# Queries projected in groups of four batches from raw transposed x, context loads in rings of six

## The chip, the cores and the metric

One core of one Trainium2 chip runs the kernel. Times are microseconds (us) on the device; the metric is the time of one execution. Engines are named TensorE (PE; PEld is its weight loads), VectorE (DVE), ScalarE (ACT), GpSimd (POOL) and SyncE (SP), whose queue issues all loads and stores here.

## The reference

Sixteen batches of x (112 rows of 256) attend to sixteen contexts (375 rows of 256); a feed-forward product with ternary weights follows.

```
q = layernorm(x) @ Wq.T + bq        # per batch, 112 x 256
k = ctx @ Wk.T + bk;  v = ctx @ Wv.T + bv
x = x + softmax(q @ k.T) @ v        # scores 112 x 375, not scaled
xn = layernorm(layernorm(x)) * gamma + beta
xq = round(xn / s) * s              # s = max(|xn|) / 127 over ALL batches
wq = alpha * sign(w) * (|w| > delta)
x = x + xq @ wq.T
```

The maximum over all batches splits the work: no feed-forward product can start before the last batch is normalised.

## The kernel before, in words

`Wq` and `Wk` are multiplied once (`qk`), so that scores are `(xn qk + bias) ctx^T`; `bk` falls out of the softmax. To keep accuracy at the fast type fp32r, each operand is split in a part `_hi` (a cast) and a part `_lo` (what the cast lost), and a product is three: hi*hi, hi*lo, lo*hi.

The order of every engine is written out by hand, and semaphores tie them together. The unit is the tick `t`. In tick `t`, TensorE does: transposes of `probs(t)`; `scores(t+1)`; in every second tick the projection of the queries of a pair of batches into `ps_q_t` (L386, 12 matmuls of 224 columns); `attend(t-1)` into `ps_att` (L399); the transposes of `xn(t+4)` (L406) and of `z(t-3)` (L417); the product of `probs_t` with `ctx_sb` into `ps_o_t` (L426). The end of that product ends the tick. Ticks 4 to 9 or 11 stand in a loop over pairs of ticks, the others are written out.

VectorE makes in a tick `o_t_lo` (L735), the normalised `xn` (L657), statistics of x (L666, L670), the negative maximum of the scores (L687), the normalised `z` (L650), the residual (L761) and its statistics (L725, L729), in every second tick two `q_t_lo` (L641), `y_max` (L784) and `xn_t_lo` (L634). ScalarE: `o_t_hi` (L561), `probs_t` (L564), two `y_t` of one batch (L553), `q_t_hi` (L539), the exponentials (L546), `xn_t_hi` (L532) and `ctx_t_hi` (L526). GpSimd: the reciprocal root of the variance for x (L307, L309), `xbv` = x + bv (L313), the same root for the residual (L320, L322), and `ctx_t_lo` (L296).

The context comes twice: `ctx_t` (transposed, 128 x 750 per batch) for scores, `ctx` for the last product, in three tiles of 125 rows, one after the other in the columns of `ctx_sb`. Both have two buffers: SyncE waits for `ctx_t_lo_ready` or `o_t_in_psum` of an earlier batch before it issues a load, in the order x(0:2), wqk, x(2:6), ctx_t(0), ctx_t(1), wvf, ctx(0), x(6:10), ctx_t(2), bv, ctx(1), ctx_t(3), x(10:16), and then ctx_t and ctx in turn.

After the last batch comes the tail: the maximum of all `y_max` (L499 to L501, L834), rounding of y on three engines, the ternary product and the stores (L505 to L518, L852, L270).

The weights' product, its parts and the first ticks (-6 to 0) are the opening.

## Time and profile before

| | us |
|---|---|
| median of 3 runs (114.92, 117.42, 119.48) | 117.42 |
| profiled execution, its span | 114.2 |

| engine | busy us | share of the span | instructions |
|---|---|---|---|
| TensorE, matmul | 98.7 | 86% | 713 |
| VectorE | 89.5 | 78% | 237 |
| ScalarE | 62.2 | 54% | 160 |
| GpSimd | 67.9 | 59% | 116 |

The busy shares are means over parts of the span with different limits, so they are read by stretch. The mean granted clock of TensorE is 0.968 of 2.4 GHz. Names such as `ps_o_t` are those of the program; a tile's buffer numbers are left out. `x1_sb` shows in the profile as `x_sb`.

### The profile page before, as it was taken

The numbers are of one execution on the slowest core, as the hardware profiler recorded it, in microseconds if no ns is written. First come the engines' busy times: TensorE is split into PE (matmuls) and PEld (weight loads), VectorE is DVE, ScalarE is ACT, GpSimd is POOL, SyncE is SP. The second block draws the span as 40 slices with busy tenths as digits, with TensorE's granted clock in tenths as the row PEclk, the third lists the DMA queues.
The fourth block names the chain that finished last, engine by engine and source line by source line (L and its number), as shares of the span: only waits on it lengthen the run. The fifth ranks groups of instructions, "written<-read, shape, count | busy, mean of one in ns | idle before, by whom it ended". The sixth has DMA issues, their size and how long they took to land.

```text
span 114.2 us, 2489 instructions
## 1 busy us (share of the span) xinstructions
PE 98.7 (86%) x713; PEld 90.0 (79%) x713; DVE 89.5 (78%) x237; ACT 62.2 (54%) x160; POOL 67.9 (59%) x116
## 2 busy tenths in 40 slices
PE   6886879619999999998998998998999999999940
PEld 6766579418999899897997997987989998878520
DVE  0447983618989999999999999999788878669830
ACT  4034675443418185783965868483885575427320
POOL 3222840825698594788688877959869543207440
PEclk9999999985599999999999999999999999999999
DMA  4999699554425354434535354464522230000785
GB/s 104 273 315 297 159 224 269 155 177 157 143 105 159 107 195 148 153 89 186 170 136 171 138 172 135 137 200 143 164 111 85 85 120 0 0 6 0 229 251 162
DMA packets 8600, 17.23 MB, mean 151 GB/s; under 512 B 592, under 2 KB 4288, under 8 KB 8592
## 3 DMA queue, kind: packets, MB, share of 16 engines
q1 hardware_dynamic: 8592, 17.13, 49.4%
q8 instruction: 4, 0.07, 0.2%
q14 instruction: 4, 0.03, 0.1%
HBM read 15.29 MB, written 1.84 MB: 150 GB/s over the span
## 4 chain that ended last, share of the span: by engine, by line
DVE 27%; PE 27%; issue 15%; DMA 15%; POOL 6%; ACT 3%; DVEq 2%; POOLq 1%; SPq 1%; ACTq 0%
PE ps_o_t L426 9%; DMA ctx_t_sb<-ctx_t 8%; DMA x_sb<-x 7%; PE ps_scores L366 4%; DVE z L650 4%; PE ps_att L399 4%; DVE q_t_lo L641 3%; DVE x_sb L761 3%; DVE stats L725 3%; DVE xn L657 2%; DVE stats L666 2%; DVE neg_max L687 2%; PE ps_scores L433 2%; PE ps_probs_t L354 2%; POOL rstd L322 2%
## 5 line engine op out<-in xcount | busy, mean ns | idle before, releaser
L296 POOL TENSOR_TENSOR ctx_t_lo<-ctx_t_sb,ctx_t_hi 128x750 fp32r<-128x750 f32 x15 | 24.8, 1650 | 5.4 <-ACT ctx_t_hi L526 5.4
L426 PE MATMUL ps_o_t<-probs_t,ctx_sb 125*128 125x112 f32 x192 | 25.5, 285 | 0.3 <-issue 0.3
L426 PEld LDWEIGHTS ps_o_t<-probs_t,ctx_sb 125*128 125x128 f32 x192 | 23.9, 200 | 0.7 <-issue 0.7
L526 ACT CAST ctx_t_hi<-ctx_t_sb 128x750 fp32r<-128x750 f32 x16 | 13.2, 826 | 7.5 <-DMA ctx_t_sb<-ctx_t 7.5
L650 DVE TENSOR_SCALAR z<-x_sb,mv,rstd 112x256 f32<-112x256 f32 (+1 forms) x16 | 15.2, 949 | 1.1 <-issue 1.0
L546 ACT ACTIVATE probs<-ps_scores,neg_max 112x375 f32<-112x375 f32 x16 | 9.2, 574 | 12.4 <-DVE neg_max L687 12.4
L553 ACT ACTIVATE y_t<-ps_z_t,wvf_sb,gamma_n 128x112 f32 (+1 forms) x31 | 12.3, 454 | 3.5 <-PE ps_z_t L417 2.7
L313 POOL TENSOR_TENSOR xbv<-x_sb,bv_all 112x256 f32<-112x256 f32 x16 | 13.3, 834 | 0.0
L657 DVE TENSOR_SCALAR xn<-x_sb,mv,rstd 112x256 f32<-112x256 f32 (+1 forms) x16 | 11.9, 743 | 1.3 <-POOL rstd L309 1.2
L307 POOL TENSOR_TENSOR ve<-mv,eps 112x1 f32<-112x1 f32 x16 | 3.6, 227 | 15.4 <-DVE mv L670 15.4
L539 ACT ACTIVATE q_t_hi<-ps_q_t,qk_b 128x224 fp32r<-128x224 f32 x15 | 5.9, 443 | 9.3 <-PE ps_q_t L386 9.3
L320 POOL TENSOR_TENSOR ve<-mv,eps 112x1 f32<-112x1 f32 x16 | 3.1, 194 | 12.5 <-DVE mv L729 12.5
L366 PE MATMUL ps_scores<-ctx_t_hi,q_t_hi 128*112 128x376 f32 x32 | 9.7, 386 | 0.5 <-ACT q_t_hi L539 0.5
L666 DVE BATCH_NORM_STATS2 stats<-x_sb 112x6 f32<-112x256 f32 (+1 forms) x16 | 6.7, 418 | 4.2 <-DMA x_sb<-x 4.2
L309 POOL TENSOR_TENSOR rstd<-ve,minus_half 112x1 f32<-112x1 f32 x16 | 9.2, 576 | 1.3
L322 POOL TENSOR_TENSOR rstd<-ve,minus_half 112x1 f32<-112x1 f32 x16 | 9.2, 575 | 1.3
L354 PE MATMUL ps_probs_t<-ident,probs 112*125 112x112 f32 x48 | 8.6, 289 | 1.6 <-ACT probs L546 1.6
L735 DVE TENSOR_TENSOR o_t_lo<-ps_o_t,o_t_hi 128x224 fp32r<-128x224 f32 x16 | 6.1, 379 | 4.8 <-ACT o_t_hi L561 4.5
L399 PE MATMUL ps_att<-wv_hi,o_t_hi 128*112 128x256 f32 x32 | 6.9, 298 | 2.7 <-ACT o_t_hi L561 2.6
L687 DVE TENSOR_REDUCE neg_max<-ps_scores 112x1 f32<-112x375 f32 x16 | 8.5, 534 | 0.6 <-PE ps_scores L366 0.5
L354 PEld LDWEIGHTS ps_probs_t<-ident,probs 112*125 112x125 f32 x48 | 6.8, 197 | 2.4 <-ACT probs L546 2.1
L366 PE MATMUL ps_scores<-ctx_t_lo,q_t_hi 128*112 128x376 f32 x32 | 8.3, 343 | 0.0
(142 smaller groups left out, 234.8 us busy)
## 6 DMA issues: line engine op xcount, KB each, us to landing
ctx_t_sb<-ctx_t SPq DMA_DIRECT2D x16, 375.0 KB, 4.8
ctx_sb<-ctx SPq DMA_DIRECT2D x16, 375.0 KB
out<-out_sb SPq DMA_DIRECT2D x7, 224.0 KB, 2.6
x_sb<-x SPq DMA_DIRECT2D x2, 448.0 KB, 10.3
x_sb<-x SPq DMA_DIRECT2D x1, 672.0 KB, 10.9
wvf_sb<-wvf SPq DMA_DIRECT2D x1, 514.0 KB, 11.1
wqk_sb<-wqk SPq DMA_DIRECT2D x1, 513.0 KB, 4.2
x_sb<-x SPq DMA_DIRECT2D x1, 224.0 KB, 2.7
```

The lines of the kernel that those rows point to most:

```text
L296: nc.gpsimd.tensor_tensor(ctx_t_lo[:, par, :, 0:SK], ctx_t_sb[:, par, :].rearrange("p (k t) -> p k t", k=KD), ctx_t_hi[:, par, :, 0:SK].bi ...
L313: nc.gpsimd.tensor_tensor(xbv[:, par, :], xb(t), bv_all[:, :], ALU.add).then_inc(xbv_ready, 1)
L322: nc.gpsimd.tensor_tensor(rstd2[:, p:p + 1], ve2[:, p:p + 1], minus_half[:, :], ALU.pow).then_inc(rstd2_ready, 1)
L354: last = nc.tensor.transpose(ps_probs_t[0:TP, j * SQ:(j + 1) * SQ], probs[:, par, j * TP:(j + 1) * TP], ident[0:SQ, 0:SQ])
L366: last = nc.tensor.matmul(ps_scores[other][0:SQ, 0:SKE], q[:, k, other, :], c[:, other, k, :], start=(i == 0 and k == 0), stop=(i == 2 and ...
L399: last = nc.tensor.matmul(ps_att[0:SQ, 0:D], o[:, k * SQ:(k + 1) * SQ], w[:, k, :], start=(i == 0 and k == 0), stop=(i == 2 and k == KD - 1))
L426: last = nc.tensor.matmul(ps_o_t[:, m * SQ:(m + 1) * SQ], ctx_sb[:, par, j, m * P:(m + 1) * P], probs_t[:, par, j, :], start=(j == 0), sto ...
L526: nc.scalar.copy(ctx_t_hi[:, other, :, 0:SK], ctx_t_sb[:, other, :].rearrange("p (k t) -> p k t", k=KD))\
L553: last = nc.scalar.activation(y_cols(b, k), ps_z_t[:, k * SQ:(k + 1) * SQ], ACT.Identity, bias=beta[:, k:k + 1], scale=gamma_n[:, k:k + 1])
L650: nc.vector.tensor_scalar(z[:, par, :], x1b(b), mv2[:, par, 0:1], rstd2[:, par:par + 1], ALU.subtract, ALU.mult).then_inc(z_ready, 1)
L657: nc.vector.tensor_scalar(xn[:, other, :], xb(t + 5), mv1[:, other, 0:1], rstd1[:, other:other + 1], ALU.subtract, ALU.mult).then_inc(xn_r ...
L687: nc.vector.tensor_reduce(neg_max[:, other:other + 1], ps_scores[other][0:SQ, 0:SK], AX.X, ALU.max, negate=True).then_inc(neg_max_ready, 1)
```

## The change

- x is also loaded transposed (`x_t`, 128 x 2 x 1792). Queries are projected from that raw x: `x_t_hi` (ScalarE) and `x_t_lo` (GpSimd), in groups of batches 0-1, 2-5, 6-9, 10-13, 14-15, with matmuls of up to 448 columns in two banks. `xn`, its transposes and `xn_t_hi/lo` are gone.
- The layer norm is folded in: the mean by centring `Wq` (`wq_c`), the factor by multiplying the scores with `rstd1` (`scale_scores`, which gives the extremum as its accumulator and writes `scaled` in SBUF), and the bias, which must not be scaled, by one more matmul with K = 3 of `qb_rows` with rows of the standard deviation. Those rows come from `group_std` on GpSimd (five small operations for a group), one transpose per batch on TensorE and a copy on ScalarE (`rows_of_std`).
- `ctx` and `ctx_t` have rings of six buffers; `ctx` is laid out in three tiles of 128 rows, padded with zeros, and `probs` to 384 columns.
- The bias bv is added for two batches at once, into `x1_sb`. `y_t` and `y_max` are made for two batches at once; rounding and output are in place. The weights' steps move to ticks 4, 5, 6 and 9.
- All loops are written out. The order of loads is new.

```diff
+GROUPS = [(0, 2), (2, 6), (6, 10), (10, 14), (14, 16)]
+RING = 6
...
-            load_x(0)
-            sp.dma_start(wqk_sb[:, :], wqk).then_inc(wqk_in, 16)
-            load_x(1)
-            load_ctx_t(0, 0)
-            load_ctx_t(1, 1)
...
+            sp.dma_start(wqb_sb[:, :], wqb).then_inc(wqb_in, 16)
+            load_x_t(0)
+            sp.dma_start(wk_sb[:, :, :], wk).then_inc(wk_in, 16)
+            load_ctx_t(0)
+            load_x(0)
+            load_ctx_t(1)
+            load_x_t(1)
+            load_ctx(0)
+            load_x(1)
+            sp.dma_start(wv_sb[:, :], wv).then_inc(wv_in, 16)
+            load_ctx_t(2)
+            sp.dma_start(bv_all[:, :], bv.partition_broadcast(SQ)).then_inc(bv_in, 16)
+            load_ctx(1)
+            sp.dma_start(wf_sb[:, :], wf).then_inc(wf_in, 16)
+            load_x(2)
+            load_ctx_t(3)
+            load_ctx(2)
+            load_x_t(2)
...
+            def group_std(g):
...
+                pool.wait_ge(mv1_ready, hi)
...
+            GROUP_STD = {1: 2, 6: 3, 9: 4}
+            LOW_X_T = {0: [(2, 0), (2, 1)], 4: [(3, 0)], 5: [(3, 1)], 8: [(4, 0), (4, 1)]}
+            for t in range(0, B + 2):
+                if 0 <= t - 2:
+                    deviation2(t - 2)
+                if 1 <= t and t + 2 < B:
+                    low_ctx_t(t + 2)
+                for g, k in LOW_X_T.get(t, ()):
+                    low_x_t(g, k)
+                if t in GROUP_STD:
+                    group_std(GROUP_STD[t])
+                if t % 2 == 0 and t + 2 < B:
+                    add_bv(t + 2)
...
+            def transpose_std(g):
+                lo, hi = GROUPS[g]
+                to = ps_z_t if g < 2 else ps_q[1]
+                pe.wait_ge(std_cols_ready, g + 1)
...
+                if t in (1, 5, 9):
+                    g = (t + 5 - 6) // 4 + 2
+                    pe.wait_ge(q_lo_ready, KD * (g - 1) + 1)
+                    project(g, 0, 0)
+                    project(g, 0, 2)
+                if t in (2, 6, 10):
+                    g = (t + 4 - 6) // 4 + 2
+                    transpose_std(g)
+                    project(g, 0, 1)
+                if t in (3, 7, 11):
+                    g = (t + 3 - 6) // 4 + 2
+                    project_bias(g, 0)
+                    project(g, 1, 0)
+                if t in (4, 8, 12):
+                    g = (t + 2 - 6) // 4 + 2
+                    project(g, 1, 1)
+                    project(g, 1, 2)
+                    project_bias(g, 1)
...
+                nc.vector.tensor_scalar(scaled[:, b % 2, :], ps_s[b % 2][0:SQ, 0:SK], rstd1[:, b:b + 1], None, ALU.mult, ALU.min,
+                                        accum_out=neg_max[:, b % 2:b % 2 + 1]).then_inc(scaled_ready, 1)
```

The order of TensorE, before, in the two ticks of the loop's pair that holds the projection (`ps_xn_t` are the transposes of `xn`):

```order
L354 MATMUL ps_probs_t<-ident,probs 125x112 x3
L366 MATMUL ps_scores<-ctx_t_hi,q_t_hi 112x376 x2
L366 MATMUL ps_scores<-ctx_t_lo,q_t_hi 112x376 x2
L366 MATMUL ps_scores<-ctx_t_hi,q_t_lo 112x376 x2
...
L386 MATMUL ps_q_t<-xn_t_hi,qk_hi 128x224 x2
L386 MATMUL ps_q_t<-xn_t_lo,qk_hi 128x224 x2
L386 MATMUL ps_q_t<-xn_t_hi,qk_lo 128x224 x2
...
L406 MATMUL ps_xn_t<-ident,xn 128x112 x2
```

And now, in tick 6, where group 3 (batches 10 to 13) has its standard deviations transposed:

```order
L371 MATMUL ps_p_t<-ident,probs 128x112 x3
L385 MATMUL ps_s<-ctx_t_hi,q_t_hi 112x376 x2
L385 MATMUL ps_s<-ctx_t_lo,q_t_hi 112x376 x2
L385 MATMUL ps_s<-ctx_t_hi,q_t_lo 112x376 x2
L416 MATMUL ps_q<-ident,std_cols 3x112 x4
L397 MATMUL ps_q<-x_t_lo,qk_hi 128x448 x2
L434 MATMUL ps_att<-wv_hi,o_t_hi 112x256 x2
L434 MATMUL ps_att<-wv_lo,o_t_hi 112x256 x2
L434 MATMUL ps_att<-wv_hi,o_t_lo 112x256 x2
L448 MATMUL ps_z_t<-ident,z 128x112 x2
L457 MATMUL ps_o_t<-probs_t,ctx_sb 128x112 x6
```

The transposes of `xn` are gone; the four of `std_cols` stand ahead of `ps_att` and of the product with the context. GpSimd before, in one tick of its loop:

```order
L307 TENSOR_TENSOR ve<-mv,eps 112x1
L309 TENSOR_TENSOR rstd<-ve,minus_half 112x1
L180 REGISTER_ALU
L313 ISA
L313 TENSOR_TENSOR xbv<-x_sb,bv_all 112x256
L320 TENSOR_TENSOR ve<-mv,eps 112x1
L322 TENSOR_TENSOR rstd<-ve,minus_half 112x1
L180 REGISTER_ALU
L296 TENSOR_TENSOR ctx_t_lo<-ctx_t_sb,ctx_t_hi 128x2x375
```

And now in its tick 6, from the root of batch 4 to the addition for batches 8 and 9:

```order
L299 TENSOR_TENSOR ve<-mv,eps 112x1
L302 TENSOR_TENSOR rstd<-ve,minus_half 112x1
L263 TENSOR_TENSOR ctx_t_lo<-ctx_t_sb,ctx_t_hi 128x2x375
L276 TENSOR_TENSOR ve<-mv,eps 112x4
L279 TENSOR_TENSOR rstd<-ve,minus_half 112x4
L281 TENSOR_TENSOR std<-ve,rstd 112x4
L283 CAST std_cols<-std 112x4x2
L285 TENSOR_TENSOR std_cols<-std,std_cols 112x4
L294 TENSOR_TENSOR x_sb<-x_sb,bv_all 112x512
```

`std_cols` of group 3 is made behind `ctx_t_lo(8)`, in the same tick in which TensorE transposes it. Last, ScalarE in the opening, now, up to the first `o_t_hi`:

```order
L597 CAST q_t_hi<-ps_q 128x224 x2
L585 CAST x_t_hi<-x_t_sb 128x448 x2
L610 ACTIVATE probs,row_sum<-scaled,neg_max 112x375
L604 CAST std_rows<-ps_z_t 3x448
L610 ACTIVATE probs,row_sum<-scaled,neg_max 112x375
L590 CAST ctx_t_hi<-ctx_t_sb 128x2x375
L620 COPY probs_t<-ps_p_t 128x336
L597 CAST q_t_hi<-ps_q 128x448 x2
L654 CAST wv_hi<-wv_sb 128x512
L585 CAST x_t_hi<-x_t_sb 128x448 x2
L615 CAST o_t_hi<-ps_o_t 128x224
```

Before, `wv_hi` stood ahead of the second exponentials, and `o_t_hi(0)` had ctx_t_hi(3) as its neighbour. Further ahead of these rows the cast `ctx_t_hi(0)` now stands before the two `qk_hi`, where it stood behind them.

## Rows read from the trace of the kernel before

**Rows 1.** Busy time by stretch: PE, PEld, DVE, ACT, POOL; granted clock, DMA share, GB/s.

```profile
50.00:60.00 10.00, 9.46 (x79) 9.14 (x78) 9.77 (x29) 7.01 (x19) 7.84 (x13) 1.00 0.46 147
88.00:92.00 4.00, 4.00 (x36) 4.00 (x33) 3.33 (x10) 2.54 (x7) 1.69 (x4) 1.00 0.29 94
```

**Rows 2.** The chain that ended last: start, us, what.

```profile
27.62 2.56 PE ps_o_t L426 x12
...
81.63 1.33 PE ps_q_t L386 x12
...
88.21 1.34 PE ps_o_t L426 x12
89.55 0.33 PE ps_probs_t L354 x3
89.88 1.04 PE ps_scores L366 x6
90.91 0.71 PE ps_att L399 x6
91.62 0.20 PE ps_z_t L417 x2
...
96.33 0.46 PE ps_scores L433 x4
```

**Rows 3.** GpSimd: groups by line (busy, mean ns).

```profile
L296 POOL TENSOR_TENSOR ctx_t_lo<-ctx_t_sb,ctx_t_hi 128x750 fp32r<-128x750 f32 x15 | 24.8, 1650 | 5.4 <-ACT ctx_t_hi L526 5.4
L307 POOL TENSOR_TENSOR ve<-mv,eps 112x1 f32<-112x1 f32 x16 | 3.6, 227 | 15.4 <-DVE mv L670 15.4
L309 POOL TENSOR_TENSOR rstd<-ve,minus_half 112x1 f32<-112x1 f32 x16 | 9.2, 576 | 1.3
L344 POOL TENSOR_TENSOR out_sb<-ffn_sb,x_sb 112x512 f32<-112x512 f32 x2 | 2.5, 1264 | 2.8 <-ACT ffn_sb L616 2.8
```

**Rows 4.** VectorE: groups by line (busy, mean ns), and one z of the timeline.

```profile
L657 DVE TENSOR_SCALAR xn<-x_sb,mv,rstd 112x256 f32<-112x256 f32 (+1 forms) x16 | 11.9, 743 | 1.3 <-POOL rstd L309 1.2
L634 DVE TENSOR_TENSOR xn_t_lo<-ps_xn_t,xn_t_hi 128x224 fp32r<-128x224 f32 x16 | 6.0, 377 | 0.8 <-ACT xn_t_hi L532 0.8
L650 DVE TENSOR_SCALAR z<-x_sb,mv,rstd 112x256 f32<-112x256 f32 (+1 forms) x16 | 15.2, 949 | 1.1 <-issue 1.0
L687 DVE TENSOR_REDUCE neg_max<-ps_scores 112x1 f32<-112x375 f32 x16 | 8.5, 534 | 0.6 <-PE ps_scores L366 0.5
L696 DVE TENSOR_SCALAR_CACHE_REDUCE w_kept<-w_abs,w_delta 128x512 f32<-128x512 f32 x1 | 0.7, 734 | 0.0
...
58.43 1.47 DVE L650 TENSOR_SCALAR z<-x_sb,mv,rstd 112x256 f32 x1
```

**Rows 5.** ScalarE: groups by line (busy, mean ns).

```profile
L526 ACT CAST ctx_t_hi<-ctx_t_sb 128x750 fp32r<-128x750 f32 x16 | 13.2, 826 | 7.5 <-DMA ctx_t_sb<-ctx_t 7.5
L546 ACT ACTIVATE probs<-ps_scores,neg_max 112x375 f32<-112x375 f32 x16 | 9.2, 574 | 12.4 <-DVE neg_max L687 12.4
L561 ACT CAST o_t_hi<-ps_o_t 128x224 fp32r<-128x224 f32 x16 | 5.5, 346 | 2.1 <-PE ps_o_t L426 1.7
```

**Rows 6.** TensorE idle ahead of the first ps_att (timeline), and stretches around it.

```profile
25.35 0.74 PE L399 MATMUL ps_att<-wv_hi,o_t_hi 128*112 128x256 f32 x2 [2.56 <-ACT o_t_hi L561]
...
24.00:26.00 2.00, 0.65 (x3) 0.69 (x4) 0.77 (x2) 1.40 (x3) 0.88 (x1) 0.76 0.34 115
30.00:32.00 2.00, 2.00 (x9) 1.96 (x9) 1.90 (x9) 0.78 (x2) 1.60 (x4) 0.53 0.24 60
```

**Rows 7.** Timeline: casts that waited for loads, and the last loads of ctx.

```profile
9.92 0.82 ACT L526 CAST ctx_t_hi<-ctx_t_sb 128x750 fp32r<-128x750 f32 x1 [0.70 <-DMA ctx_t_sb<-ctx_t]
...
14.30 0.63 ACT L592 ACTIVATE w_abs<-wvf_sb 128x512 f32<-128x512 f32 x1 [0.97 <-DMA wvf_sb<-wvf]
...
24.14 0.82 ACT L526 CAST ctx_t_hi<-ctx_t_sb 128x750 fp32r<-128x750 f32 x1 [2.94 <-DMA ctx_t_sb<-ctx_t]
...
80.30 9.54 SPq L243 DMA_DIRECT2D ctx_sb<-ctx  x3
```

More of the change, by code:

```diff
@@ new lines, in scores @@
+            def scores(b):
+                g, i = GROUP_OF[b]
+                c = cols(i)
+                at_least(pe, scaled_ready, b - 1)
+                pe.wait_ge(ctx_hi_ready, b + 1)
+                for step, (q, ct) in enumerate(((q_t_hi, ctx_t_hi), (q_t_hi, ctx_t_lo), (q_t_lo, ctx_t_hi))):
+                    if step == 1:
+                        pe.wait_ge(*((ctx_lo0_ready, 1) if b == 0 else (ctx_lo_ready, b)))
+                    for k in range(KD):
+                        if i == 0 and step != 1:
+                            pe.wait_ge(q_hi_ready if step == 0 else q_lo_ready, KD * g + k + 1)
+                        last = nc.tensor.matmul(ps_s[b % 2][0:SQ, 0:SKE], q[:, g % 2, k, c], ct[:, b % 2, k, :],
+                                                start=(step == 0 and k == 0), stop=(step == 2 and k == KD - 1))
+                last.then_inc(scores_ready, 1)
@@ new lines, in project @@
+            def project(g, m, part):
+                n = width(g)
+                w, xt = ((qk_hi, x_t_hi), (qk_hi, x_t_lo), (qk_lo, x_t_hi))[part]
+                for k in range(KD):
+                    if part == 0:
+                        pe.wait_ge(x_t_hi_ready, KD * g + k + 1)
+                    if part == 1:
+                        pe.wait_ge(x_t_lo_ready, KD * g + k + 1)
+                    nc.tensor.matmul(ps_q[m][:, 0:n], w[:, k, m * P:(m + 1) * P], xt[:, g % 2, k, 0:n],
+                                     start=(part == 0 and k == 0), stop=False)
@@ new lines, in _, with projections @@
+            for part in range(3):
+                project(1, 1, part)
+            transpose_std(1)
+            transpose_probs(0)
+            for m in range(KD):
+                project_bias(1, m)
+            gather_ctx(0)
+            def projections(t):
+                if t in (1, 5, 9):
[16 more added lines that the diff above has]
+                    project_bias(g, 1)
@@ L864 @@
     SK = ctx_1024.shape[1]
[L865 removed]
+    KD, KT = D // P, -(-SK // P)
     def halves(w_t):
```

1126 lines of the change are left out of this document (554 added, 572 removed).

## Prediction

> **What bounds the kernel now.** I read the share of each engine by stretch first, then the chain that ended last, then the groups of instructions for prices. The reader should see three parts. In the middle VectorE is full (9.77 of 10 us) and TensorE nearly so, GpSimd at 7.84 [rows 1]. From 88 us on VectorE has gaps (3.33 of 4) and TensorE has none [rows 1]: a batch then takes what TensorE needs, 1.34 + 0.33 + 1.04 + 0.71 + 0.20 = 3.62 us from one ps_o_t to the next [rows 2]. The projection of the queries costs 1.33 more for each pair [rows 2], the transposes of xn 0.2 more for each batch. The marks are the ends of two products with ctx: of batch 1 at 27.62 + 2.56 = 30.18, of batch 15 at 96.33 [rows 2]. Opening 30.2, fourteen batches 66.15, end part 17.9: span 114.2. A batch of the middle takes 4.7, where TensorE alone would need 3.62 + 0.67 + 0.2 = 4.5.
>
> **The end part** keeps its instructions but for in-place tiles. I take it as unchanged, +0; VectorE's one reduction over two batches (about 0.6) stands ahead of the last z, where GpSimd's reciprocal root (0.23 + 0.58) hides it [rows 3]; without that cover 0.3 is lost.
>
> **The middle, what is removed.** xn (0.74 mean) and xn_t_lo (0.38) go, and with them 1.1 us of VectorE's 4.7 [rows 4]. neg_max (0.53) becomes a scaling with accumulator of the same 375 columns. The trace doesn't have it from PSUM; the bounds are 0.53 from below and 0.73 for 512 columns from above, and by size I take 0.6. VectorE then needs 3.7 to 3.9 a batch. On ScalarE and GpSimd sums stay about level: xn's small operations become group_std.
>
> TensorE becomes the bound. Fourteen batches at 3.62 are 50.7. A matmul of 448 columns isn't in the trace: one of 224 takes 1.33/12 = 0.11, one of 376 1.04/6 = 0.17, so 0.2 by the slope; the bounds are 0.17 and 2 x 0.11 = 0.22. Group 2 has ten of its fourteen left after batch 1 and four small transposes (0.1 each): 2.4; group 3 has 14 x 0.2 + 0.4 = 3.2; group 4, of two batches, 14 x 0.11 + 0.2 = 1.75. Sum 58.0, against 66.15: **-8.1 us** if nothing else waits. With 0.17 and 0.22 it is 1 us less or 0.6 more.
>
> **The middle, what waits anew.** Follow tick 6. TensorE does transposes of probs and scores (1.4 us) and then wants std_cols of group 3. GpSimd makes them in its own tick 6, behind ctx_t_lo of batch 8, which waits for ScalarE's o_t_hi (0.35), probs_t (between 0.35 and 0.83 for 336 columns, say 0.45) and ctx_t_hi (0.83) [rows 5]: that one lands about 1.85 us into the tick. Then ctx_t_lo 1.65, at 3.5. Then five small operations: 0.23, a power of four columns, and three of 0.2 to 0.23, with about 0.07 between [rows 3]. The power took 0.58 for one column; four cost between 0.58 and, if what it takes beyond an addition (0.35) is paid per column, 1.6. So the group takes 1.7 to 2.7, and I take 2.2, between. TensorE can go on at 5.7 to 5.9 instead of 1.4: **+4.4** (3.9 to 4.9). Behind the wait stand, on TensorE, the x_t_lo product, attend(5), z and the product with ctx; on ScalarE rows_of_std stands ahead of the exponentials of batch 7, and on VectorE the residual. Nobody can fill it. In tick 2 the same wait is shorter: group 2 needs mv of batches 8 and 9, aggregated behind the residual; I take **+0.6** (0 to 1.2). For group 4 GpSimd is a tick ahead: 0.
>
> The clock. TensorE was idle for 2.56 us before the first ps_att; its granted clock was 0.76 in 24 to 26 us and 0.53 in 30 to 32 [rows 6], and in between ps_o_t took 2.56 where it takes 1.34 at full clock [rows 2]: half speed, 1.2 GHz of 2.4, from about 25.0 to 31.9. Idle for 4.4 us in tick 6 is longer than that, so the likely case has the same fall there. A low stretch of 6.8 us loses half its work, 3.4 us; **+3.2**, with bounds 0 and 3.4. The Trainium skill (TensorE: Matmul & The Clock Gate, section Why this matters for your kernels) says that gaps of idle between bursts of matmuls put the clock back to its low level; that speaks against this change. By that rule the loss is certain, by the one fall in the trace it is likely; the sum has it either way.
>
> Queues near full: in tick 4 VectorE has a weight step (0.73), two q_t_lo of 448 columns and y_max of a pair together, and in ticks 4 and 8 GpSimd has ctx_t_lo, x_t_lo (about 1.0 for 448, by size from 1.65 for 750), an addition of two batches (1.26) and the root: 4.7, of which ctx_t_lo must wait until 1.85. One z took 1.47, against a mean of 0.95 [rows 4], in the stretch where GpSimd is fullest. I put **+1.5** (0 to 3) on these. Middle: -8.1 + 4.4 + 0.6 + 3.2 + 1.5 = **+1.6**.
>
> **The opening.** Loads are reordered and there are 1.84 MB of x_t more. Landings before, by what was queued up to them: 1.60 MB at 9.9, 2.5 MB at 14.3, and ctx_t of batch 3 at 24.1 [rows 7]. Now ctx_t(0) is at 1.14 MB, about 8.0 by the same slope. ScalarE casts it (0.83) ahead of the two qk_hi (0.35 each), so these are there at 9.5; qk_lo (0.8 for two) and the first projections (12 x 0.11, in part beside it) to 11.0. Statistics of x follow on VectorE (11.5), group_std(0) to 13.0, transposes and rows 13.8, ctx_t_hi 14.6, q_t_hi 15.3. GpSimd: ctx_t_lo(1) 16.3, two x_t_lo 18.4; mv of group 1 comes at 18.9, since x of that group (3.06 MB) lands at about 16 and four statistics and a scaling stand between; group_std(1) 21.0. TensorE waits for it ahead of the transposes of probs(0). ScalarE then has in a row std rows 0.5, the exponentials of batch 1 (0.6 and its accumulator, 0.8), ctx_t_hi 0.8, probs_t 0.4, two q_t_hi 1.1, wv_hi 0.6, two x_t_hi 1.1 and o_t_hi 0.4: 21.5 + 5.7 = 27.2; VectorE q_t_lo to 27.5. Then scores 0.4, projection 0.8, attend(0) 0.7, product with ctx 1.35: 30.8 at full clock, up to 34.0 at half; I take 32.3, against 30.2: **+2.1** (+0.6 to +3.8).
>
> The last load in front, x_t of group 2, is at 6.2 MB, and does it land before 25.7, when ScalarE asks? In the tail of the loads only ctx is left in flight: three issued from 80.30 on, and in 88 to 92 us 0.29 of the 16 engines were busy, with 94 GB/s [rows 1, 7]. So a 125-row ctx load keeps about five engines busy. Of 3.85 MB of other loads up to ctx_t(3), each engine has 0.24 MB; with two ctx loads on five, those have 0.39 MB, and that took until 24.1. 6.2 MB over sixteen is 0.39 MB too, so about 24: hidden. If 128 rows still went to five, add 3 to 4 us to the opening. The Trainium skill (DMA: Bandwidth & Descriptors, section on why a DMA increments its semaphore by 16) has 128 rows on sixteen and 125 on five. The trace agrees on the five; no row has a 128-row ctx.
>
> **Sum.** +2.1 + 1.6 = +3.7: a span of 117.9. The execution profiled (114.2) lies close to the fastest of the three (114.92) and 3.2 under the median, 117.42, with which the prediction is compared: 117.4 + 3.7 = 121.1.
>
> **Rivals.**
> - *The removed work decides* (faster). No fall of the clock in tick 6, and the first batch at full clock: -8.1 + 4.4 + 0.6 + 0.5 + 0.6 = -2.0, and with a cheap power and short matmuls -3.5 to -4: 113.5 to 115.4. For it: VectorE's relief is certain, and neither low stretch needs to come. Against it: it needs both. It decides once middle and opening together lose less than 5.7 of the 8.1. 0.2.
> - *The waits are there and the clock stays up in one of the two places*: -0.5 to +2.3, 117 to 119.7. For it: a fall took 2.6 us idle after a stretch that was already half idle, and tick 6 comes after full ones. 0.32.
> - *GpSimd becomes the bound*: its 4.0 to 4.3 us a batch are less than TensorE's 4.4 in group ticks, but by under 0.4. If z waits for it each time (1.47), ticks 1 to 10 cost 0.5 more each: +8, 126. 0.1.
> - *The forecast*, +2.3 to +6: 119.7 to 123.5. 0.38.
>
> **Numbers.** About 2% is what a measurement of this kernel can tell from no change. Faster 0.2; within 2% 0.32; slower 0.48. The range of 8 in 10 is 113.5 to 126.5, the likeliest case's own 119.7 to 123.5.
>
> **What would show it.** Right: TensorE idle for about 4 us at transpose_std of group 3, ended by GpSimd's std_cols, with its clock at half behind it; the second ctx product's end at 31 to 34; batches in TensorE's pace of 3.6 to 4.4 elsewhere, and VectorE under nine tenths. Wrong: that wait under 2 us, or an opening under 30; a DMA as the releaser of x_t_hi in group 2; GpSimd full and z waiting in each batch.

## The result and the profile after

| | before | after |
|---|---|---|
| median, us | 116.72 (4 runs, 114.92 to 119.48) | 127.79 (4 runs, 127.20 to 130.33) |
| profiled execution, its span | 114.2 | 125.5 |
| opening, to the end of the ctx product of batch 1 | 30.2 | 37.8 |
| middle, fourteen batches | 66.15 | 69.2 |
| end part | 17.9 | 18.5 |
| VectorE busy | 89.5 | 78.0 |

The changed kernel takes 1.103 times as long, 95% interval 1.089 to 1.116: slower. The ratios and intervals, here and below, use only the executions within 1.5% of the fastest of their kernel, while the medians hold all of them. Of the 11.3 us more in the span, 7.6 lie in the opening, 3.0 in the middle and 0.6 in the end part. VectorE shows 11.5 us less busy time, and the time did not fall with it; how much of that was work is taken up with g1 below. The marks of the changed kernel are the product with ctx of batch 1 (it lasts 1.34 us to the next instruction, as in [rows 2]) and that of batch 15, which ends at about 107.0:

```profile
36.46 1.49 PE L457 MATMUL ps_o_t<-probs_t,ctx_sb 128*128 128x112 f32 x12
...
105.47 1.50 PE L457 MATMUL ps_o_t<-probs_t,ctx_sb 128*128 128x112 f32 x12
```

Busy time by stretch, the changed kernel, columns as in [rows 1]:

```profile
30.00:32.00 2.00, 0.00 (x0) 0.00 (x0) 2.00 (x1) 0.00 (x0) 2.00 (x3) 1.00 1.07 270
50.00:60.00 10.00, 9.60 (x69) 8.65 (x67) 8.88 (x27) 6.63 (x16) 8.65 (x9) 1.00 0.53 166
60.00:70.00 10.00, 6.08 (x36) 5.53 (x36) 5.72 (x14) 3.16 (x8) 5.52 (x10) 0.83 0.21 73
92.00:96.00 4.00, 4.00 (x32) 3.77 (x31) 2.61 (x8) 3.11 (x8) 3.05 (x3) 1.00 0.00 0
```

Two places stand out. In 30 to 32 us TensorE and ScalarE do nothing, while VectorE is "busy" for the whole 2 us with one instruction, beside three of GpSimd. In 60 to 70 TensorE works 6.1 of 10 us. At 50 us GpSimd has 8.65 where [rows 1] had 7.84, VectorE 8.88 for 9.77.

The first place, VectorE and GpSimd in the timeline of the changed kernel:

```profile
26.93 1.27 POOL L294 TENSOR_TENSOR x_sb<-x_sb,bv_all 112x512 f32<-112x512 f32 x1
26.98 5.19 DVE L842 TENSOR_TENSOR wv_lo<-wv_sb,wv_hi 128x512 fp32r<-128x512 f32 x1 [4.46 <-ACT wv_hi L654]
28.17 2.23 POOL L269 TENSOR_TENSOR x_t_lo<-x_t_sb,x_t_hi 128x448 fp32r<-128x448 f32 x2
30.36 1.25 POOL L294 TENSOR_TENSOR x_sb<-x_sb,bv_all 112x512 f32<-112x512 f32 x1
31.58 2.10 POOL L263 TENSOR_TENSOR ctx_t_lo<-ctx_t_sb,ctx_t_hi 128x750 fp32r<-128x750 f32 x1
32.09 1.14 DVE L722 TENSOR_TENSOR q_t_lo<-ps_q,q_t_hi 128x448 fp32r<-128x448 f32 x2
...
32.75 0.51 PE L385 MATMUL ps_s<-ctx_t_hi,q_t_lo 128*112 128x376 f32 x1 [2.94 <-DVE q_t_lo L722]
```

wv_lo starts 0.05 us behind an operation of GpSimd and is shown as 5.19 us long. GpSimd's four operations behind follow each other without a gap, and ctx_t_lo, the last, takes 2.10 where its mean is 1.69. Behind wv_lo on VectorE stands q_t_lo, for which TensorE waits.

The second place, tick 6, GpSimd and TensorE in the timeline (to compare with [rows 2] and [rows 6]):

```profile
59.57 0.54 POOL L302 TENSOR_TENSOR rstd<-ve,minus_half 112x1 f32<-112x1 f32 x1
60.09 1.63 POOL L263 TENSOR_TENSOR ctx_t_lo<-ctx_t_sb,ctx_t_hi 128x750 fp32r<-128x750 f32 x1
60.15 1.72 DVE L762 TENSOR_SCALAR z<-x_sb,mv,rstd 112x256 f32<-112x256 f32 x1 [0.65 <-POOL rstd L302]
61.69 0.24 POOL L276 TENSOR_TENSOR ve<-mv,eps 112x4 f32<-112x4 f32 x1
62.01 1.03 POOL L279 TENSOR_TENSOR rstd<-ve,minus_half 112x4 f32<-112x4 f32 x1
...
63.92 0.91 PE L416 MATMUL ps_q<-ident,std_cols 112*3 112x112 f32 x4 [4.32 <-POOL std_cols L285]
64.51 1.09 PE L397 MATMUL ps_q<-x_t_lo,qk_hi 128*128 128x448 f32 x2
```

This is the wait that was forecast, 4.32 us. The clock behind it, stretches of 2 us of the same kernel:

```profile
62.00:64.00 2.00, 0.08 (x1) 0.08 (x2) 1.46 (x5) 0.00 (x0) 1.77 (x5) 0.92 0.00 0
64.00:66.00 2.00, 2.00 (x9) 1.71 (x10) 0.00 (x0) 1.13 (x3) 1.08 (x1) 0.50 0.00 0
66.00:68.00 2.00, 2.00 (x16) 2.00 (x15) 0.95 (x4) 0.00 (x0) 0.00 (x0) 0.73 0.00 0
```

Read in finer stretches, it is at half from 63.7 to 67.1 only, 3.4 us. Groups by line of the changed kernel, for [rows 3, 4]:

```profile
L762 DVE TENSOR_SCALAR z<-x_sb,mv,rstd 112x256 f32<-112x256 f32 x16 | 10.6, 660 | 4.8 <-POOL rstd L302 4.7
L731 DVE TENSOR_SCALAR_CACHE_REDUCE scaled<-ps_s,rstd 112x375 f32<-112x375 f32 x16 | 9.7, 604 | 4.1 <-PE ps_s L385 3.8 <-issue 0.2
L279 POOL TENSOR_TENSOR rstd<-ve,minus_half 112x4 f32<-112x4 f32 (+1 forms) x5 | 5.6, 1119 | 0.4
```

### The profile page after: what moved, and what is told of

The parts are those of the page before. It is cut to its first block, busy times and chain, and to the rows that moved or that the text cites. A ratio compares the mean times of both kernels' runs of the same rounds, so it can differ in the third digit from the quotient of the medians.

```text
span 125.5 us, 2151 instructions
## 1 busy us (share of the span) xinstructions
PE 104.7 (83%) x695; PEld 92.1 (73%) x695; DVE 78.0 (62%) x217; ACT 59.7 (48%) x140; POOL 70.9 (56%) x115
## 4 chain that ended last, share of the span: by engine, by line
PE 50%; POOL 17%; DVE 11%; ACT 6%; issue 5%; DMA 5%; SPq 1%; POOLq 1%; ACTq 0%; DVEq 0%
PE ps_o_t L457 13%; PE ps_s L385 8%; PE ps_att L434 8%; PE ps_q L397 6%; POOL ctx_t_lo L263 5%; DMA ctx_t_sb<-ctx_t 5%; DVE wv_lo L842 4%; POOL x_t_lo L269 4%; POOL rstd L279 3%; PE ps_s L365 3%; PE ps_z_t L448 3%; DVE z L762 3%; ACT ctx_t_hi L590 3%; PE ps_p_t L371 2%; PE ps_q L404 1%
## 5 line engine op out<-in xcount | busy, mean ns | idle before, releaser
L457 PE MATMUL ps_o_t<-probs_t,ctx_sb 128*128 128x112 f32 x192 | 25.1, 282 | 1.0 <-ACT probs_t L620 1.0
L457 PEld LDWEIGHTS ps_o_t<-probs_t,ctx_sb 128*128 128x128 f32 x192 | 23.6, 198 | 1.6 <-ACT probs_t L620 1.3
L610 ACT ACTIVATE probs<-scaled,neg_max 112x375 f32<-112x375 f32 x16 | 9.7, 609 | 15.0 <-DVE scaled L731 15.0
L762 DVE TENSOR_SCALAR z<-x_sb,mv,rstd 112x256 f32<-112x256 f32 x16 | 10.6, 660 | 4.8 <-POOL rstd L302 4.7
L731 DVE TENSOR_SCALAR_CACHE_REDUCE scaled<-ps_s,rstd 112x375 f32<-112x375 f32 x16 | 9.7, 604 | 4.1 <-PE ps_s L385 3.8
L385 PE MATMUL ps_s<-ctx_t_hi,q_t_lo 128*112 128x376 f32 x32 | 9.1, 361 | 3.0 <-DVE q_t_lo L722 2.9
L385 PE MATMUL ps_s<-ctx_t_hi,q_t_hi 128*112 128x376 f32 x32 | 9.8, 391 | 0.5 <-ACT q_t_hi L597 0.5
L294 POOL TENSOR_TENSOR x_sb<-x_sb,bv_all 112x512 f32<-112x512 f32 x8 | 10.2, 1274 | 0.0
L302 POOL TENSOR_TENSOR rstd<-ve,minus_half 112x1 f32<-112x1 f32 x16 | 8.8, 550 | 1.3
L385 PE MATMUL ps_s<-ctx_t_lo,q_t_hi 128*112 128x376 f32 x32 | 8.6, 352 | 0.0
```

What stands on the lines that cost most here:

```text
L294: nc.gpsimd.tensor_tensor(x1_sb[:, b:b + 2, :], x_sb[:, b:b + 2, :], bv_all[:, :].unsqueeze(1).to_broadcast([SQ, 2, D]), ALU.add).then_inc ...
L385: last = nc.tensor.matmul(ps_s[b % 2][0:SQ, 0:SKE], q[:, g % 2, k, c], ct[:, b % 2, k, :], start=(step == 0 and k == 0), stop=(step == 2 a ...
L457: last = nc.tensor.matmul(ps_o_t[:, m * SQ:(m + 1) * SQ], ctx_sb[:, b % RING, j, m * P:(m + 1) * P], probs_t[:, b % 2, j * SQ:(j + 1) * SQ ...
L610: nc.scalar.activation(probs[:, b % 2, 0:SK], scaled[:, b % 2, :], ACT.Exp, bias=neg_max[:, b % 2:b % 2 + 1], scale=-1.0, accum_out=row_su ...
L731: nc.vector.tensor_scalar(scaled[:, b % 2, :], ps_s[b % 2][0:SQ, 0:SK], rstd1[:, b:b + 1], None, ALU.mult, ALU.min, accum_out=neg_max[:, b ...
L762: nc.vector.tensor_scalar(z[:, b % 2, :], x1_sb[:, b, :], mv2[:, b % 2, 0:1], rstd2[:, b % 2:b % 2 + 1], ALU.subtract, ALU.mult).then_inc( ...
```

## The experiments

Marks in this table are the starts of the ctx products (ps_o_t) of batch 1 and batch 15 in the timeline; they are 27.4, 94.8 and a span of 114.2 in the kernel before and 36.5, 105.5 and 125.5 in the changed one. Ratios are to the kernel before, run on the same chip beside each group of kernels (its median was 115.5 to 116.9). The executions of one kernel differ by 0.3 to 4.7 us (those of e1 by 7.9) and the profiled one is any of them. So a difference in time is called shown where the intervals don't overlap or every execution of one kernel is faster than every one of the other; marks and spans show where a thing happens.

| kernel | median us | ratio (95%) | batch 1 | batch 15 | span |
|---|---|---|---|---|---|
| a1_pool_waits | 124.40 | 1.084 (1.070 to 1.098) | 31.5 | 102.6 | 122.5 |
| a2_std_tick5 | 124.95 | 1.087 (1.071 to 1.102) | 38.5 | 105.3 | 125.2 |
| a3_warm_tick6 | 126.04 | 1.101 (1.087 to 1.115) | 36.2 | 103.9 | 123.9 |
| a4_before_ctx128 | 110.49 | 0.956 (0.941 to 0.972) | 22.9 | 89.5 | 109.0 |
| b1_wv_early | 124.11 | 1.063 (1.048 to 1.078) | 32.1 | 103.6 | 123.6 |
| d1_std_ahead | 118.51 | 1.019 (1.000 to 1.037) | 31.7 | 97.3 | 117.3 |
| d2_all | 117.12 | 1.010 (1.001 to 1.018) | 30.6 | 94.6 | 113.8 |
| e1_ctx125 | 129.62 | 1.124 (1.108 to 1.140) | 34.5 | 106.7 | 126.7 |
| f1_all_z_first | 113.82 | 0.987 (0.970 to 1.004) | 30.1 | 91.9 | 112.5 |
| f2_z_first | 128.22 | 1.109 (1.086 to 1.132) | 37.2 | 106.6 | 126.6 |
| f4_all_warm | 113.17 | 0.976 (0.956 to 0.997) | 31.9 | 92.5 | 112.0 |
| f3_ctx128_z_first | 110.00 | 0.956 (0.937 to 0.974) | 23.7 | 90.3 | 109.6 |
| g1_ctx128_z_first | 108.30 | 0.939 (0.932 to 0.945) | 22.3 | 87.2 | 106.6 |
| g2_std2_ahead | 111.97 | 0.973 (0.965 to 0.981) | 28.8 | 90.5 | 109.9 |

### The 5.2 us of wv_lo: a1_pool_waits and b1_wv_early

```diff
             low_ctx_t(2)
+            pool.wait_ge(wv_lo_ready, 1)
             add_bv(0)
```

> The changed kernel, with one wait more: GpSimd waits until wv_lo is done before it adds bv to batches 0 and 1. In the changed kernel wv_lo (VectorE, two tensors from SBUF) took 5.19 us from 26.98 to 32.17, where it took 0.68 before, and GpSimd had no gap from 26.93 to 31.58. Theory A, VectorE can't begin such an operation while GpSimd's follow each other: wv_lo takes 0.7, q_t_lo(1) comes at about 28 instead of 32.1, the second ctx product ends at about 33.5 instead of 37.8, the span falls by 4 to 4.5 us to about 121. Theory B, the operation was slow because 1.07 of the DMA engines were busy with loads, or for its operands: it stays near 5 us and the span stays at 125 to 126.

```diff
             exponentials(0)
+            act.wait_ge(wv_in, 16)
+            nc.scalar.copy(wv_hi[:, :, :].rearrange("p k d -> p (k d)"), wv_sb[:, :]).then_inc(wv_hi_ready, 1)
             rows_of_std(1)
...
-            act.wait_ge(wv_in, 16)
-            nc.scalar.copy(wv_hi[:, :, :].rearrange("p k d -> p (k d)"), wv_sb[:, :]).then_inc(wv_hi_ready, 1)
```

> The changed kernel with ScalarE's cast wv_hi directly behind the exponentials of batch 0, so that VectorE's wv_lo stands where GpSimd has a gap (21.9 to 25.4 us). Theory A (VectorE's subtraction of two SBUF operands took 5.2 us only because GpSimd's operations followed each other without a gap): wv_lo takes 0.7 us at about 22.6, the second product with ctx starts near 31 where it was 36.5, and as behind the wait on GpSimd (122.5 us of span) some of it goes into the tick-2 wait for group_std(2): span 121.5 to 122.5, time 123.5 to 124.5. Theory B (the 5.2 us stood for something else on VectorE's queue, its operands' place for instance): the product stays at 35 or later and the time within 1 us of the changed kernel's 127.8.

The row of wv_lo in the timeline of a1, then of b1:

```profile
27.02 0.69 DVE L843 TENSOR_TENSOR wv_lo<-wv_sb,wv_hi 128x512 fp32r<-128x512 f32 x1 [4.46 <-ACT wv_hi L655]
```

```profile
24.28 0.67 DVE L842 TENSOR_TENSOR wv_lo<-wv_sb,wv_hi 128x512 fp32r<-128x512 f32 x1
```

Both make it 0.7 us, once at the same place with GpSimd held back, once in GpSimd's gap. The loads in flight aren't the cause: the DMA share was 1.04 in a1 (26 to 28 us) and 1.05 in b1 (24 to 26), and 1.06 to 1.11 in the changed kernel (26 to 30). The product of batch 1 starts 4.9 us earlier in a1 (31.5 for 36.5): its end, about 32.9, is near where the forecast had it (32.3). wv_lo is 4.5 us shorter there; the rest goes with the clock, which in a1 is full from 30.2 to 37.1, where the changed kernel has a half stretch from 33.0 to 36.4, just behind TensorE's wait for q_t_lo. So the opening's loss beyond the forecast is this one instruction, with what followed from it. In time, every execution of a1 (at most 125.2) is faster than every one of the changed kernel (at least 127.2). The whole of a1 is only 3.0 us shorter, where 4 to 4.5 were expected; tick 2 gave the rest back: TensorE waits 1.16 us for std_cols, z takes 1.73 beside ctx_t_lo, and the clock is at half from 37.1 to 40.5.

### Tick 6: a2_std_tick5 and a3_warm_tick6

```diff
-            GROUP_STD = {1: 2, 6: 3, 9: 4}
+            GROUP_STD = {1: 2, 5: 3, 9: 4}
...
-            X_STATS = {..., 4: (12,), 5: (13,), ...}
+            X_STATS = {..., 4: (12, 13), ...}
```

> The changed kernel, with group_std of group 3 one tick earlier on GpSimd (tick 5) and the statistics of batch 13 in tick 4 on VectorE. Theory A, TensorE's wait of 4.32 us in tick 6 is only the place of those five small operations in GpSimd's order, and the fall of the clock behind it costs another 1.7: the wait goes under 0.5, the clock stays at 1.00 around 64 to 68 us, the span falls by 5 to 6 us. Theory B, GpSimd is near full, so that the work moved costs as much in tick 5 or 7: the span falls by less than 2.

```diff
                 if t in (2, 6, 10):
+                    if t == 6:
+                        pe.wait_ge(scaled_ready, 7)
+                        keep_warm(ps_s[0], 18)
                     transpose_std(g)
```

> The changed kernel, with 18 idle matmuls put into the wait of tick 6 (about 3.9 us of them), ahead of the transposes of std_cols. The wait stays, only the clock is kept up. Theory A, the clock's fall behind the wait is paid in full: half clock for 3.4 us is gone, the span falls by 1.5 to 1.9. Theory B, a slower TensorE there is hidden by other waits in ticks 6 and 7: the span falls by less than 0.5.

a2 gained 2.8 us in the median, between its two theories (5 to 6, and under 2). Its timeline around tick 6:

```profile
62.73 0.21 POOL L285 TENSOR_TENSOR std_cols<-std,std_cols 112x4 fp32r<-112x4 f32 x1
62.89 0.19 POOL L299 TENSOR_TENSOR ve<-mv,eps 112x1 f32<-112x1 f32 x1
62.99 0.28 PEld L416 LDWEIGHTS ps_q<-ident,std_cols 112*3 112x3 f32 x4 [1.66 <-POOL std_cols L285]
...
63.67 1.64 POOL L263 TENSOR_TENSOR ctx_t_lo<-ctx_t_sb,ctx_t_hi 128x750 fp32r<-128x750 f32 x1
63.73 1.73 DVE L762 TENSOR_SCALAR z<-x_sb,mv,rstd 112x256 f32<-112x256 f32 x1 [2.51 <-POOL rstd L302]
...
65.52 0.41 PE L448 MATMUL ps_z_t<-ident,z 112*128 112x112 f32 x2 [0.84 <-DVE z L762]
```

The wait for std_cols fell to 1.33 us, but the root of batch 4 now stands behind group_std; z comes 2.5 us late, and takes 1.73 because it meets ctx_t_lo. Part of the wait moved from one queue's head to another's, which is the direction of its Theory B.

a3 puts a number on the clock: with matmuls of ones in the wait it stayed at 1.00 in all stretches from 62 to 68 us. From the start of the product of batch 5 to that of batch 6 it takes 8.86 us (56.53 to 65.39), where the changed kernel takes 10.27 (56.78 to 67.05): 1.4 us, and 1.6 in the span. That agrees with half of 3.4 us, and is half of the term of 3.2. The times can't size it: the median is 1.75 us lower, and the ratios, 1.101 and 1.103, overlap almost wholly.

### 128-row tiles of ctx: a4_before_ctx128 and e1_ctx125

a4 is the kernel before, with this alone of the change:

```diff
-    TP = SK // KT
+    TP = P
...
-    ctx_t = ctx.reshape(B, SK // KT, KT, KD, P).transpose(0, 4, 3, 2, 1).reshape(B, P, KD * SK)
+    ctx_t = ctx.reshape(B, SK, KD, P).transpose(0, 3, 2, 1).reshape(B, P, KD * SK)
+    ctx_rows = np.zeros((B, KT * P, D), ctx.dtype)
+    ctx_rows[:, :SK] = ctx
```

> The kernel before, with one part of the change alone: ctx in three tiles of 128 rows, padded with zeros, probs padded to 384 columns. Theory A, 125 rows keep only five engines busy, and two such loads ahead delay ctx_t of batch 3: it lands at 20 to 21 instead of 24.1, TensorE's wait of 2.56 us shrinks, and the span falls by 2 to 4 us. Theory B, the loads in front are limited by bytes alone: ctx_t(3) lands at 23.5 to 24.5 and the span is within 1 us of the kernel before.

e1 is the changed kernel with ctx and probs_t in tiles of 125 rows again, and the transposes of probs in blocks of 125 columns; one of its lines:

```diff
-        ctx_sb = sb("ctx_sb", [P, RING, KT, D])
+        ctx_sb = sb("ctx_sb", [TP, RING, KT, D])
```

> The changed kernel with ctx in tiles of 125 rows as before, all else as changed. Theory A (a 125-row load goes over five DMA engines only, a 128-row one over sixteen, and 1.84 MB more of x_t make the loads of the opening the bound then): x_t_hi or ctx_t_hi of the opening waits for loads, +3 to +5 us: time 131 to 133. Theory B (with rings of six and the new order of loads the opening is bound by engines, not by loads): within 1 us of 127.8.

a4 is 4.4% faster than before. Its timeline, at the places of [rows 6, 7]:

```profile
19.80 0.82 ACT L529 CAST ctx_t_hi<-ctx_t_sb 128x750 fp32r<-128x750 f32 x1 [0.44 <-DMA ctx_t_sb<-ctx_t]
...
21.01 0.47 PE L402 MATMUL ps_att<-wv_hi,o_t_hi 128*112 128x256 f32 x2 [0.29 <-ACT o_t_hi L564]
```

ScalarE waited 2.94 us for the load of ctx_t ahead of o_t_hi(0) in the kernel before, and with it TensorE 2.56; now 0.44 and 0.29, the clock doesn't fall ahead of the last microseconds, and batch 1 is 4.5 us earlier. The expectation had 2 to 4 us of span; 5.2 came. In e1 the loads' own rows say the same (issues by line, KB each, median us to landing; e1, then the changed kernel):

```profile
ctx_t_sb<-ctx_t SPq DMA_DIRECT2D x16, 375.0 KB, 14.6
```

```profile
ctx_t_sb<-ctx_t SPq DMA_DIRECT2D x16, 375.0 KB, 5.0
```

In the time the answer of e1 is between its two theories: +1.8 us in the median, with overlapping intervals. The trace shows the wait for a load that its Theory A had, and a wv_lo that met less of GpSimd's work:

```profile
29.18 1.28 POOL L295 TENSOR_TENSOR x_sb<-x_sb,bv_all 112x512 f32<-112x512 f32 x1
29.23 1.77 DVE L843 TENSOR_TENSOR wv_lo<-wv_sb,wv_hi 128x512 fp32r<-128x512 f32 x1 [4.81 <-ACT wv_hi L655]
...
32.00 1.03 ACT L586 CAST x_t_hi<-x_t_sb 128x448 fp32r<-128x448 f32 x2 [2.80 <-DMA x_t_sb<-x_t]
```

Here wv_lo again starts 0.05 us behind the addition, but GpSimd's next operation waits for x_t_hi, until 32.65, and wv_lo takes 1.77 us: with no operation beside it it took 0.7, with one 1.8, with four 5.2. Against a1, where it takes 0.69, batch 1 is 3.0 us later (34.5 for 31.5), and 1.1 of these are wv_lo's own. Two effects lay over each other in this run; it doesn't measure the tiles' worth by itself, a4 does. The Trainium skill (DMA: Bandwidth & Descriptors, section on why a DMA increments its semaphore by 16) has 125 rows on five engines and 128 on sixteen. The landing times of 14.6 and 5.0 us agree; how many engines a load of 128 rows had, no row here counts.

### Spreading GpSimd's work: d1_std_ahead and d2_all

```diff
             group_std(1)
-            low_ctx_t(2)
             add_bv(0)
+            add_bv(2)
+            low_ctx_t(2)
...
-            GROUP_STD = {1: 2, 6: 3, 9: 4}
+            GROUP_STD = {4: 3, 9: 4}
+            ADD_BV = {2: 4, 3: 6, 6: 8, 7: 10, 10: 12, 12: 14}
-            LOW_X_T = {..., 4: [(3, 0)], 5: [(3, 1)], ...}
+            LOW_X_T = {..., 5: [(3, 0), (3, 1)], ...}
...
+                if t == 1:
+                    group_std(2)
...
+            for b in range(6, 10):
+                x_stats(b)
...
-            X_STATS = {1: (8, 9), 2: (10,), 3: (11,), 4: (12,), 5: (13,), 6: (14,), 7: (15,)}
+            X_STATS = {2: (10, 11), 3: (12, 13), 6: (14,), 7: (15,)}
```

> The edit of b1_wv_early, and group_std always a tick or more ahead of TensorE's transposes: statistics of batches 6 to 9 in the opening, group_std(2) first in GpSimd's tick 1, statistics of 10 to 13 in ticks 2 and 3, group_std(3) in tick 4; to make room, GpSimd adds bv for batches 0 to 3 in its gap of the opening and else in the ticks with least work, and both x_t_lo of group 3 stand in tick 5. Theory A (the waits at transpose_std are what the change lost; GpSimd has room if its work is spread): no wait for std_cols in ticks 2 and 6, no fall of the clock behind it; from a1's span of 122.5 it gains 0.6 + 2.5 + 6.0: span 113 to 114.5, time 114.5 to 116, no slower than before (116.2). Theory B (GpSimd is close to being the bound, so that a wait taken away here comes back as a late root for z, as in a2_std_tick5, where 5 to 6 us were expected and 2.8 came): span 117 to 119, with TensorE waiting on z in several ticks.

```diff
-            keep_warm(ps_z_t, 18)
+            keep_warm(ps_z_t, 10)
...
-            keep_warm(ps_s[1], 14)
+            keep_warm(ps_s[1], 6)
...
-            high_ctx_t(0)
             for m in range(KD):
...
+            high_ctx_t(0)
```

> d1_std_ahead, with fewer keep_warm matmuls ahead of the weights' product (10 for 18) and in the tail (6 for 14), and ctx_t_hi(0) behind the two qk_hi. Theory A: TensorE's matmuls of ones stand in its way at both ends (they lasted 6.4 us at half clock in the opening and 3.1 us in the tail): 1 to 2 us less than d1_std_ahead. Theory B: both ends wait for something else (loads, statistics), so within 0.5 us of d1_std_ahead; and if the clock falls for want of them, up to 2 us more.

d1 has no wait for std_cols left in ticks 2 and 6 and no fall of the clock behind tick 1: from a ratio of 1.063 (b1) to 1.019. That is some 5 us, shown, where Theory A had 8 to 9.5 of span; the span of 117.3 is that of its Theory B, and so is the reason, TensorE waits for z three times (1.28, 0.75, 1.11 us). d2 is 1.4 us lower in the median, and the intervals overlap. What the tail gives can be read from the marks. From the start of batch 15's product to the end, d1, like a1, a2, a3, b1, e1, f2 and the changed kernel, takes 19.9 to 20.1 us with the 14 calls of matmuls of ones; d2 takes 19.2 with 6, though TensorE then waits 0.96 us for the last z. f4 and g2 take 19.4 to 19.5. f1, with the same 6, takes 20.6: its clock was at half from 99.9 to 103.4. The z rows of d2, with GpSimd's beside them:

```profile
53.16 1.65 POOL L263 TENSOR_TENSOR ctx_t_lo<-ctx_t_sb,ctx_t_hi 128x750 fp32r<-128x750 f32 x1
53.23 1.72 DVE L766 TENSOR_SCALAR z<-x_sb,mv,rstd 112x256 f32<-112x256 f32 x1 [1.54 <-POOL rstd L302]
```

The root releases both at once: ctx_t_lo is next on GpSimd's queue and starts 0.07 us sooner, and z waits it out. In d2 and in the changed kernel this meets three z of sixteen; the others take 0.4.

### z ahead of ctx_t_lo: f1_all_z_first, f2_z_first, f3_ctx128_z_first, g1_ctx128_z_first

```diff
                 if 1 <= t and t + 2 < B:
+                    at_least(pool, z_ready, t - 1)
                     low_ctx_t(t + 2)
```

> d2_all, in which TensorE still waited on z for 1.29, 0.76 and 1.14 us, each z being 1.72 us long where it started within 0.1 us of GpSimd's ctx_t_lo (1.65); GpSimd now waits for z(t-2) ahead of ctx_t_lo(t+2). Theory A (the two take turns on the SBUF operands, and whoever comes second waits the other out): every z takes 0.4 us, those three waits go, and the span falls by 3.2 from 113.8 to 110.5 or 111. Theory B (the wait only moves: ctx_t_lo then ends 0.5 us later and TensorE waits for it or for the root instead): span 113 to 114.5.

> The changed kernel with that one wait alone (z before ctx_t_lo on GpSimd), wv_lo and group_std as they are. Theory A: the z waits of TensorE (0.65 in tick 2, 0.94 in tick 8) go and nothing else does, since the wait of 4.3 us in tick 6 and the 5.2 us of wv_lo have other places: 1 to 2 us less than the changed kernel, span 123.5 to 124.5. Theory B: group_std stands behind the later ctx_t_lo, so the wait in tick 6 grows by what z gains: span within 0.5 of 125.5.

In f1 every z is short. One line of the tile's view (min, median, max ns):

```profile
L767 DVE TENSOR_SCALAR z<-x_sb,mv,rstd x16: 403/412/415, 33.9 to 97.1; 112x256 f32<-112x256 f32 x16
```

TensorE waits for z nowhere in the middle: the three waits of 3.2 us in all are gone from the trace. The stretch between the starts of batches 1 and 15 falls from 64.0 to 61.8 us, the span only to 112.5, between the theories, as the tail had the fall of the clock above. The ratio goes from 1.010 to 0.987, with intervals that overlap by 0.003. In f2, with the same z, nothing is won: GpSimd's ctx_t_lo starts at 60.88 behind z, and the wait for group_std grows from 4.32 to

```profile
65.11 0.91 PE L417 MATMUL ps_q<-ident,std_cols 112*3 112x112 f32 x4 [5.54 <-POOL std_cols L285]
```

The same edit gave about 2% where GpSimd's results are needed a tick later, and nothing that can be told (1.109 for 1.103) where they are needed now.

f3 and g1 do it in a4, the kernel before with 128-row tiles. f3 has `z_ready, t - 1` there and g1 `z_ready, t`:

```diff
+                    if have(t + 3, 0, B - 1):
+                        at_least(pool, z_ready, t)
                     low_ctx_t(t + 3, other)
```

> The kernel before with 128-row tiles of ctx (a4_before_ctx128, span 109.0) and GpSimd's ctx_t_lo behind z in every tick from 2 on. There z took 1.03 us in the mean (16.5 in all) where it takes 0.41 alone, and VectorE is full at 9.77 of 10. Theory A: VectorE's batch falls by up to 0.6 us and TensorE (4.5 us a batch against 4.76 measured) becomes the bound: 3 to 3.5 us less, span 105.5 to 106, time 107 to 107.5. Theory B (GpSimd loses as much as VectorE gains, and roots and xbv come later): span 108.5 to 110.

> As f3_ctx128_z_first, in which GpSimd waited for the z of batch t-2 in its tick t, while the root that it has just made there is that of batch t-1, and so the z that starts with ctx_t_lo is z(t-1); now it waits for that one. z there kept its mean of 1.03 us. Theory A: z falls to 0.41, VectorE's batch by 0.6 us, and TensorE (4.5 us a batch against 4.76) is the bound: span 105.5 to 106.5 against 109.0 without the wait. Theory B (GpSimd's chain of root, ctx_t_lo, root, xbv is as tight as VectorE's, and holding ctx_t_lo back until z has run puts the next scores or roots late): span 109 to 112.

f3 was aimed one batch too early: its wait never held, z kept 1.03 us, the time stayed at 0.956. g1 waits for the right one. VectorE's group z and the stretch of [rows 1], in g1:

```profile
L655 DVE TENSOR_SCALAR z<-x_sb,mv,rstd 112x256 f32<-112x256 f32 (+1 forms) x16 | 7.4, 460 | 2.2 <-issue 1.3 <-POOL rstd L325 0.5
```

```profile
50.00:60.00 10.00, 9.57 (x79) 9.36 (x78) 8.40 (x29) 7.07 (x21) 8.02 (x14) 1.00 0.48 155
```

VectorE went from 9.77 to 8.40 of 10 us without losing an instruction: of the 15.2 us of z in [rows 4], 6.6 were work (16 times 0.41) and 8.6 waiting for GpSimd, shown as busy. The 11.5 us of busy time that VectorE lost by the change aren't all work either: 4.6 are z's waiting, 4.5 the other way are wv_lo's, and xn, which is gone, took 0.74 us in the mean where it takes 0.41 at its shortest. The price in g1 is on the other side: TensorE waits 3.7 us in all for ctx_t_lo ahead of its scores, 0.3 in a4. The stretch between batches 1 and 15 is 64.9 us for a4's 66.6, the span 106.6, at the edge of Theory A. This kernel is the fastest of all here, 0.939 of before (0.932 to 0.945) and 2.2 us under a4 in the median; the interval overlaps that of a4 by 0.004, but the slowest of its executions (108.5) is under the fastest of a4 and f3 (109.4).

### The rest: f4_all_warm and g2_std2_ahead

The first edit is to f1, the second to f4.

```diff
+            keep_warm(ps_z_t, 10)
             transpose_std(0)
```

> f1_all_z_first, with ten matmuls of ones (2.2 us at full clock) ahead of the transposes of group 0's standard deviations, where TensorE waited 2.95 us in d2_all; its clock was half from 15.2 to 18.6 and from 25.4 to 28.8 us in that kernel. Theory A (idle there takes the clock down, and the first product with ctx took 2.51 for 1.5 because of it): the low stretch at 15 us goes, 0.5 to 1.5 us less than f1. Theory B (the opening waits for ScalarE and GpSimd, so a slower TensorE is hidden): within 0.5 us of f1.

```diff
             low_ctx_t(2)
+            group_std(2)
+            low_x_t(2, 0)
...
-            LOW_X_T = {0: [(2, 0), (2, 1)], ...}
+            LOW_X_T = {1: [(2, 1)], ...}
-                if t == 1:
-                    group_std(2)
```

> f4_all_warm with group_std(2) directly behind ctx_t_lo(2) in the opening, and x_t_lo of group 2 split, one part behind it and one behind ctx_t_lo(3), so that ctx_t_lo(3) no longer stands behind the whole. Theory A (GpSimd's order at tick 1 costs the slow tick 2): TensorE's wait for ctx_t_lo ahead of scores(3) goes, 0.7 to 1.2 us less than f4: span about 111. Theory B (GpSimd was full from 27 to 36 us anyway, and it is the sum of its work that counts): within 0.4 us of f4's 112.0.

Both are inconclusive in time. f4 is 0.6 us under f1 in the median, g2 1.2 under f4, and the intervals overlap. In the trace the ten matmuls did what Theory A of f4 said: f1's half stretch from 14.6 to 21.4 us is in neither f4 nor g2. But the clock of the two profiled executions differs elsewhere: in f4 it rose to full at 10.4 us and was at half again from 27.5 to 30.9, in g2 it rose at 7.0 and stayed (24 to 32 us, f4, then g2):

```profile
24.00:32.00 8.00, 6.71 (x36) 6.04 (x35) 4.00 (x15) 6.30 (x16) 7.22 (x10) 0.79 1.06 315
```

```profile
24.00:32.00 8.00, 7.04 (x52) 6.64 (x53) 4.01 (x14) 6.59 (x17) 6.87 (x9) 1.00 1.06 322
```

The ctx product of batch 1 starts 3.1 us later in f4, and ahead of scores(3) f4 had no wait over 0.5 us that g2 could take away (g2 has 0.40 there, f1 0.96). So Theory A of g2 isn't shown. How much of the 3.1 us is the clock and how much g2's order wasn't separated.

g2, with 0.973 of before (0.965 to 0.981), is the best form of the changed kernel that was run. Beside it ran g1, the kernel before with the tiles and one wait, and it is 3.7 us faster, with intervals far apart. The marks say where. Between the starts of batches 1 and 15 g2 takes 61.7 us and g1 64.9: the removed work is worth 3.2 us there. Up to batch 1 g2 takes 28.8 and g1 22.3: the changed opening costs 6.5, and what in it costs how much wasn't separated. The end is the same, 19.4.

## Why the prediction was wrong

The direction was right, and the range too low: 121.1 us was forecast (113.5 to 126.5), 127.8 measured. In the span +3.7 were forecast and +11.3 came. Of the 7.6 us between them 5.5 are the opening, 1.5 the middle and 0.6 the end part.

- **The opening, +2.1 forecast, +7.6 measured: the step that failed.** The prediction counted "VectorE q_t_lo to 27.5" straight behind ScalarE's row of casts. It gave ScalarE's wv_hi its 0.6 and had no term for wv_lo, which stands between the two on VectorE. By its nearest row, 0.7 us, that would have been little. It was 5.19, because GpSimd ran four operations without a gap beside it. a1 takes away 4.9 us of the 5.5 that were missed, and then the product ends at 32.9 against 32.3 forecast. That the rest of the step held was in part luck: ScalarE's row began at 23.4 and not at 21.5, and was shorter than put, so that o_t_hi was done at 28.2 in a1 for 27.2. Stretches at half clock, which the term had only as a middle between 30.8 and 34.0, came three times: 15.9 to 19.3, 26.1 to 29.5 and 33.0 to 36.4.
- **Landings.** x_t of group 2 was hidden, as argued from five against sixteen engines; in e1, with 125 rows, ScalarE waits 2.80 us for it. But the same reading, applied to the change's own first product, had more in it than was drawn: 128-row tiles alone bring 5.2 us of span to the kernel before (a4). The change has this gain inside, and loses more than it elsewhere; no rival of the prediction had it in its sum.
- **Tick 6, +4.4 forecast, 4.32 measured.** Right, in place, releaser and size. The power of four columns took 1.03 (bounds 0.58 and 1.6), scaled 0.60 (forecast 0.6).
- **The clock, +3.2 forecast.** The fall came, but 3.4 us long, not the 6.8 of [rows 6]: 1.4 to 1.6 us by a3. The mechanism was right and the size twice too large for this execution. It is not a fixed size: in the same tick the fall was 3.4 us long behind waits of 4.32 (also in a1 and b1), and 6.8 behind 4.70 in e1 (61.9 to 68.7) and 5.54 in f2 (62.9 to 69.8). The four executions of the changed kernel had mean granted clocks of 0.944, 0.945, 0.908 and 0.911; by span times twice what is missing to 1, an estimate, that is 14 us at half clock in the first two and 23 in the other two, which are also the slower ones.
- **Tick 2, +0.6 forecast.** 0.86 us at std_cols and, behind it, 0.65 at z: 1.5.
- **Queues near full, +1.5 forecast.** It was put on fullness, from a z of 1.47 us. It is a collision at a fixed place: a z released by the same root as ctx_t_lo takes 1.3 us longer. In the changed kernel that met three z; they have 10.6 us in all for 6.6 alone, so 4.0 of waiting, only partly on TensorE's path (0.65 and 0.94 us).
- **The removed work, -8.1 forecast.** No run shows it whole. In f4 and g2, which have nearly none of the waits, the stretch between the starts of batches 1 and 15 is 60.6 and 61.7 us, against 67.3 before (66.15 between the ends) and 64.9 in g1: TensorE doesn't get to 58.0. Of ticks 3 to 14 of the changed kernel, five are in the pace of 3.6 to 4.4 that was to show it (5, 10, 11, 13 and 14). Ticks 6 to 8 of g2 take 5.08, 5.02 and 4.95 us. Tick 7 of g2 lasts from 53.03 to 58.05; its rows from the last scores on:

```profile
55.35 0.50 PE L390 MATMUL ps_s<-ctx_t_hi,q_t_lo 128*112 128x376 f32 x2
55.78 0.47 PE L409 MATMUL ps_q<-std_rows,qb_rows 3*128 3x448 f32 x1
56.18 0.68 PE L402 MATMUL ps_q<-x_t_hi,qk_hi 128*128 128x448 f32 x2
56.69 0.28 PE L432 MATMUL ps_att<-w_count_sum,ones 128*128 128x2 f32 x2
56.83 0.47 PE L439 MATMUL ps_att<-wv_hi,o_t_hi 128*112 128x256 f32 x2
57.13 0.40 PE L439 MATMUL ps_att<-wv_lo,o_t_hi 128*112 128x256 f32 x2
57.37 0.40 PE L439 MATMUL ps_att<-wv_hi,o_t_lo 128*112 128x256 f32 x2
57.80 0.41 PE L453 MATMUL ps_z_t<-ident,z 112*128 112x112 f32 x2
```

  The prediction's terms give it 3.62 + 3 x 0.2 = 4.2. Of the 0.8 more, the bias product has 0.2 (0.40 to the next start for the 0.2 put, though it lasts 0.47 as other single products of 448 columns do), the two of x_t_hi 0.1, a weights' step 0.14 that the sum had nowhere, and the rest are delays of under 0.25, the longest ahead of z. In tick 6 the x_t_lo product takes 0.93 for 0.4. The other ticks weren't taken apart.
- **The end part, +0 forecast, +0.6 measured.** The part doesn't keep its instructions, as was put: the kernel before has 12 passes of ones ahead of the last transposes (1.52 us, from 99.10), the changed one 28 (3.14 us). With 12 passes instead (d2 against d1, whose tails differ in nothing else) the end part is 0.8 us shorter.
- **The rivals.** "The removed work decides" needed the short waits that only f1, f4 and g2 have, and they come to 0.97 to 0.99 of before, with the padding's gain inside; the padding alone is at 0.956. "GpSimd becomes the bound" had the right engine and the wrong reason: not its sum of work but what stands in front of whom on its queue, and what it holds up on VectorE while it runs. Of the signs named, the wait at transpose_std and VectorE under nine tenths (8.88 of 10) came, the product's end at 31 to 34 and TensorE's pace didn't.

## What to carry to other kernels

A busy engine in a profile may be an engine that waits: compare an instruction's duration with its shortest of the same form before taking work off that engine: more than half of z's busy time was waiting, and one wait on the other engine (g1) ended most of it. Where two engines' operations on SBUF operands are released by the same event, order them, the short one first, provided that what the long one makes isn't needed in the same tick (f2). Judge a restructuring by its opening as well as by its steady part: here the middle won 3.2 us and the opening lost 6.5 (g2 against g1). And when a change comes in one piece, price its small parts alone: the padding of ctx to 128 rows was worth 4.4%, and the rest of the change, before GpSimd's order was changed, cost 12% (e1) to 15% (1.103 over 0.956).

## What was not expected of the hardware

- A VectorE subtraction with two SBUF operands didn't get its turn between GpSimd's operations: it waited through four of them, 5.19 us for 0.69, and through one in e1, 1.77. GpSimd pays as well when it comes second: ctx_t_lo took 2.10 for 1.65. The Trainium skill (SBUF — State Buffer, section Who interferes with whom) has these two engines share a pair of ports that one holds exclusively for an instruction. The rows agree with the exclusive turn; by that rule alone the wait would have ended with the operation under way, at 28.2, and it ended at about 31.5 (its end, 32.17, less the 0.69 that it takes alone). That it stood through all four is read from the rows and from the three lengths; how the turn is given out no run shows.
- The wait is booked as busy time of the instruction, also for z, an operation with one SBUF tensor and two columns of scalars: 0.41 us alone, up to 1.74 beside ctx_t_lo.
- After a wait of 4.3 us in a full stretch, TensorE's clock was at half for 3.4 us; after 4.70 us at the same place in e1, and after 2.56 us in a half idle stretch before [rows 6], it was at half for 6.8.
